# Moving the diagonal, the residual addition and the weight copies of a mixture-of-experts graph network

**Profiler page.** One profiled execution on the slowest core, in us unless ns is written; L12 is line 12 of the kernel. 1 busy time (PEld: TensorE's weight loads), 2 busy tenths in 40 slices (PEclk: granted clock), 3 DMA queues, 4 the chain that ended last, 5 costly groups with the idle time before them and its releaser, 6 DMA issues. The chain is left out here.

```text
span 1656.4 us, 19039 instructions
## 1 busy us (share of the span) xinstructions
PE 1380.0 (83%) x6644; PEld 1135.0 (69%) x6644; DVE 894.7 (54%) x1215; ACT 495.5 (30%) x927; POOL 254.6 (15%) x239
## 2 busy tenths in 40 slices
PE   4887775988864899876899999999979999779638
PEld 3666654777753667655788888887858888579627
DVE  7677756666545944935444222246664444434474
ACT  3998962444432212123113111131131000012200
POOL 2112115344412623720000000000000000000000
PEclk9989987999985989987999999999989999879859
DMA  5111114655425665726666533346566444180002
GB/s 181 44 58 46 40 55 138 238 188 170 154 102 210 243 228 177 262 98 240 223 213 223 197 134 134 134 170 227 190 221 208 134 134 146 49 345 1 0 13 111
DMA packets 103234, 251.69 MB, mean 152 GB/s; under 512 B 7420, under 2 KB 47102, under 8 KB 95844
## 3 DMA queue, kind: packets, MB, share of 16 engines
q1 hardware_dynamic: 84708, 223.99, 38.7%
q0 software_dynamic: 4032, 14.68, 2.5%
q10 hardware_dynamic: 14400, 11.80, 2.1%
HBM read 160.91 MB, written 89.53 MB: 151 GB/s over the span
## 5 line engine op out<-in xcount | busy, mean ns | idle before, releaser
L170 PE MATMUL sage_ps_own<-w_sage,sage_feat_t 128*128 128x512 f32 x1920 | 451.6, 395 | 7.3 <-DVE sage_feat_t L1843 3.7
L170 PEld LDWEIGHTS sage_ps_own<-w_sage,sage_feat_t 128*128 128x128 f32 x1920 | 364.3, 191 | 84.4 <-DMA sage_feat_t<-nodes_t_dram 4.4
L2135 PE MATMUL sage_ps_sum<-neighbours,sage_counts 128*128 128x512 f32 x800 | 187.6, 393 | 0.0
L2135 PEld LDWEIGHTS sage_ps_sum<-neighbours,sage_counts 128*128 128x128 f32 x800 | 150.9, 190 | 31.2
L170 PE MATMUL attend_ps_h<-hidden,attend_weights 128*128 128x512 f32 x600 | 162.7, 422 | 3.0 <-DVE attend_weights L869 3.0
L568 ACT ACTIVATE gh_steps<-gh_iota,gh_step_at 128x128 f16<-128x128 f16 x500 | 148.8, 390 | 13.3 <-issue 13.3
L170 PE MATMUL gh_ps_h<-w_gnn,gh_normed_t 128*128 128x512 f32 x480 | 129.0, 421 | 9.0 <-POOL w_gnn L354 3.8
L170 PEld LDWEIGHTS attend_ps_h<-hidden,attend_weights 128*128 128x128 f32 x600 | 116.2, 201 | 28.1 <-issue 3.4
L170 PEld LDWEIGHTS gh_ps_h<-w_gnn,gh_normed_t 128*128 128x128 f32 x480 | 94.7, 204 | 30.1 <-POOL w_gnn L354 4.7
L492 DVE SCALAR_TENSOR_TENSOR gh_row_hot<-gh_row_t,col_id 128x640 f16<-128x640 f32 x100 | 78.6, 848 | 47.0 <-issue 47.0
L170 PE MATMUL expert_ps_y<-expert_w_t,expert_hidden_t 128*128 128x512 f32 x288 | 80.2, 441 | 17.7 <-DVE expert_hidden_t L1423 17.7
(11 more groups left out here) (316 smaller groups left out, 1719.0 us busy)
## 6 DMA issues: line engine op xcount, KB each, us to landing
w_raw<-in_L_ffn_W SPq DMA_DIRECT2D x16, 2048.0 KB, 8.7
sage_feat_t<-nodes_t_dram SPq DMA_DIRECT2D x30, 1024.0 KB, 5.9
sage_counts_raw<-turned_dram SPq DMA_DIRECT2D x20, 640.0 KB, 3.9
sage_x<-x_dram SPq DMA_DIRECT2D x20, 512.0 KB, 6.4
x_dram<-sage_x SPq DMA_DIRECT2D x20, 512.0 KB, 3.5
nodes_t_dram<-sage_feat_t SPq DMA_DIRECT2D x10, 1024.0 KB, 6.1
nodes_t_dram<-sage_out_t SPq DMA_DIRECT2D x10, 1024.0 KB, 4.1
y_dram<-attend_zero SPq DMA_DIRECT2D x36, 256.0 KB, 4.9
```

The costliest lines, as they stand in the source:

```text
L170: last = pe.matmul(out[:, a:b], left(l, k), right(r, k)[:, a:b], start=start and n == 0, stop=stop and n == 2)
L2135: last = pe.matmul(ps_sum[:, a:a + HALF], left[:, j, :], nodes[:, j, r, a:a + HALF], start=start, stop=stop)
```

**Timings so far.**

| what | value |
|---|---|
| time, median of 3 runs | 1657.93 us (1657.31 to 1664.5) |
| the profiled execution's own time | 1658.17 us |
| its span in the profile | 1656.4 us |
| busy: PE / PEld / DVE / ACT / POOL | 1380.0 / 1135.0 / 894.7 / 495.5 / 254.6 us |
| stretch 345 to 514 us (attention): PE / DVE / ACT / POOL busy | 132.53 / 93.68 / 65.15 / 56.14 us of 169 |
| stretch 640 to 720 us (experts): PE / DVE / ACT / POOL busy | 70.63 / 57.44 / 14.66 / 42.04 us of 80 |

**Computes.**

```python
# graph attention (1250 nodes, 1024 features), after h = layernorm(x) @ W
al, ar = h @ a_l, h @ a_r
e = jnp.exp(-leaky_relu(al[src] + ar[dst], 0.1))
rowsum = segment_sum(e, src)
h_prime = segment_sum(e[:, None] * h[dst], src) / (rowsum[:, None] + EPS)
x = x + elu(h_prime)
# mixture of 8 experts, W1 1024x512, W2 512x1024, on f = layernorm(x)
probs = softmax(f @ w_gate + b_gate)
route_p, route_idx = max(probs), argmax(probs)
y = relu(f @ W1[e] + b1[e]) @ W2[e] + b2[e]      # for every expert e
x = x + y[route_idx] * route_p[:, None]
```

**Modification.** In attention, `diag` is made by ACT instead of DVE, one tile further ahead, and `left` comes after step 1 of a tile instead of step 0. POOL adds `above` to `x` before it weighs the next tile, and weighs one tile ahead instead of two. In the expert phase the high copies of both weights move from POOL to ACT, W1 gets two homes in SBUF so that it is prepared two experts ahead, the result `y` of a tile is evicted and stored in the next tile's turn (with an empty first tile), the weight loads are issued by POOL instead of SP, and the biases are prepared in fewer steps.

```diff
-            def diagonal(t):
-                if t >= 2:
-                    dve.wait_ge(s_left, t - 1)
-                dve.tensor_scalar(diag[:, t % 2, :], g.ident[:], g.sides[:, t, 0:1], None, ALU.mult).then_inc(s_diag, 1)
-
...
-            diagonal(0)
-            diagonal(1)
...
-                if t == 0:
-                    diagonal(2)
...
-                if t + 2 < T and t:
-                    diagonal(t + 2)
...
-            for t in (0, 1):
-                weigh(t)
-                add_up(t)
+            weigh(0)
+            add_up(0)
             for t in range(T + 2):
                 if 1 <= t <= T:
                     add_above(t - 1)
-                if t + 2 < T:
-                    weigh(t + 2)
-                    add_up(t + 2)
+                if t + 1 < T:
+                    weigh(t + 1)
+                    add_up(t + 1)
...
+
+            def diagonal(t):
+                if t >= 2:
+                    act.wait_ge(s_left, t - 1)
+                act.activation(diag[:, t % 2, :], g.ident[:], ACT.Copy, scale=g.sides[:, t, 0:1]).then_inc(s_diag, 1)
 
...
+            diagonal(0)
+            diagonal(1)
...
+            diagonal(2)
...
+                if t + 3 < T:
+                    diagonal(t + 3)
...
+                between = {1: [], 2: [], 4: [], 5: [], 7: [], 9: []}
...
-                    between[0].append(lambda: left(t + 2))
+                    between[1].append(lambda: left(t + 2))
...
-    B = 2 * X
...
-        w1_t = sb("w1_t", [P, 2, K, M], F32R)
...
-            sp.dma_start(b1_raw[0:B:2, :], b1[:, :]).then_inc(s_b_raw, 16)
-            sp.dma_start(b1_raw[1:B:2, :], b1[:, :]).then_inc(s_b_raw, 16)
-            sp.dma_start(b2_raw[0:B:2, :], b2[:, :]).then_inc(s_b_raw, 16)
-            sp.dma_start(b2_raw[1:B:2, :], b2[:, :]).then_inc(s_b_raw, 16)
+            sp.wait_ge(s_zero, 3)
+            for at in (0, 32):
+                sp.dma_start(b1_raw[at:at + X, :], b1[:, :]).then_inc(s_b_raw, 16)
+                sp.dma_start(b2_raw[at:at + X, :], b2[:, :]).then_inc(s_b_raw, 16)
...
-            def load_weights(e):
-                sp.wait_ge(s_w1, K * e)
-                sp.dma_start(w1_raw[:], w1[e].rearrange("(k p) m -> p k m", p=P)).then_inc(s_w1_raw, 16)
-                sp.wait_ge(s_w2, KM * e)
-                sp.dma_start(w2_raw[:], w2[e].rearrange("(k p) d -> p k d", p=P)).then_inc(s_w2_raw, 16)
...
-                if e + 1 < X:
-                    load_weights(e + 1)
...
-                    sp.reg_add(loads, loads, 1)
-                    sp.wait_ge(s_turn, loads)
+                    sp.reg_add(nth, nth, 1)
+                    sp.reg_add(after, after, 1)
+                    sp.wait_ge(s_y_taken, nth)
+                    store_y()
+                    sp.wait_ge(s_turn, after)
                     load_rows(ahead)
                     sp.reg_add(tile, tile, 1)
                     sp.reg_add(to, to, P)
-                    sp.wait_ge(s_y_taken, loads)
-                    sp.dma_start(g.y_dram[ds(sp.snap(to, min_val=0, max_val=(S - 1) * P), P), :], y[:]).then_inc(s_y_out, 16)
...
+            pool.memset(b1_raw[:], 0.0).then_inc(s_zero, 1)
+            pool.memset(b2_raw[:], 0.0).then_inc(s_zero, 1)
...
-            pool.wait_ge(s_plan, PLAN)
-            used = pool.alloc_register("used")
-            pool.reg_mov(used, 0)
-            for e in range(1, X):
-                pool.reg_add(used, used, tiles_of(pool, e - 1))
-                pool.wait_ge(s_w1_raw, 16 * e)
-                pool.wait_ge(s_hidden, used)
-                pool.wait_ge(g.always, 1)
-                for k in range(K):
-                    pool.tensor_copy(w1_t[:, 0, k, :], w1_raw[:, k, :]).then_inc(s_w1_high, 1)
-                pool.wait_ge(s_w2_raw, 16 * e)
-                pool.wait_ge(s_y, used)
-                pool.wait_ge(g.always, 1)
-                for k in range(KM):
-                    pool.tensor_copy(w2_t[:, 0, k, :], w2_raw[:, k, :]).then_inc(s_w2_high, 1)
-            pool.free_register(used)
+
+            def load_w1(e):
+                pool.wait_ge(s_w1, K * e)
+                pool.dma_start(w1_raw[:], w1[e].rearrange("(k p) m -> p k m", p=P)).then_inc(s_w1_raw, 16)
+
+            def load_w2(e):
+                pool.wait_ge(s_w2, KM * e)
+                pool.dma_start(w2_raw[:], w2[e].rearrange("(k p) d -> p k d", p=P)).then_inc(s_w2_raw, 16)
+            load_w1(1)
+            load_w2(1)
+            for e in range(2, X):
+                load_w1(e)
+                if e > 2:
+                    load_w2(e - 1)
+            load_w2(X - 1)
...
-            dve.wait_ge(s_rows_high, 1)
-            rows_low()
...
+            bias(dve.tensor_scalar(pair[:], g.row_id[0:B, :], 32.0, -32.0, ALU.is_ge, ALU.mult))
+            bias(dve.tensor_tensor(pair[:], pair[:], g.row_id[0:B, :], ALU.add))
...
+            dve.wait_ge(s_rows_high, 1)
+            rows_low()
...
-            for raw, high, both in ((b1_raw, b1_high, b1_t), (b2_raw, b2_high, b2_t)):
-                bias(dve.tensor_copy(high[:], raw[:]))
-                bias(dve.tensor_tensor(raw[:], raw[:], high[:].bitcast(F32), ALU.subtract))
-                bias(dve.tensor_scalar(raw[:], raw[:], odd[:, 0:1], None, ALU.mult))
-                bias(dve.scalar_tensor_tensor(both[:], high[:].bitcast(F32), odd[:, 1:2], raw[:], ALU.mult, ALU.add))
+            for raw, both in ((b1_raw, b1_t), (b2_raw, b2_t)):
+                bias(dve.tensor_copy(both[:], raw[:]))
+                bias(dve.tensor_tensor(both[32:B, :], raw[32:B, :], both[32:B, :].bitcast(F32), ALU.subtract))
             assert biases[0] == BIASES
             w2_low(0)
+            w1_low(1)
...
+                if e + 2 < X:
+                    w1_low(e + 2)
                 if e + 1 < X:
-                    w1_low(e + 1)
                     w2_low(e + 1)
...
-            for k in range(K):
-                act.activation(w1_t[:, 0, k, :], w1_raw[:, k, :], ACT.Copy).then_inc(s_w1_high, 1)
+            def w1_high(e):
+                if e:
+                    act.wait_ge(s_w1_raw, 16 * e)
+                for k in range(K):
+                    act.activation(w1_t[:, e % 2, 0, k, :], w1_raw[:, k, :], ACT.Copy).then_inc(s_w1_high, 1)
+
+            def w2_high(e):
+                if e:
+                    act.wait_ge(s_w2_raw, 16 * e)
+                for k in range(KM):
+                    act.activation(w2_t[:, 0, k, :], w2_raw[:, k, :], ACT.Copy).then_inc(s_w2_high, 1)
+
+            w1_high(0)
             act.wait_ge(s_turn, 1)
             rows_high()
-            for k in range(KM):
-                act.activation(w2_t[:, 0, k, :], w2_raw[:, k, :], ACT.Copy).then_inc(s_w2_high, 1)
+            w2_high(0)
+            w1_high(1)
...
+                    act.wait_ge(s_y_out, stored)
+                    act.wait_ge(s_y, nth)
+                    act.activation(y[:], ps_y[:], ACT.Copy).then_inc(s_y_taken, 1)
...
-                    act.wait_ge(s_y_out, stored)
-                    act.wait_ge(s_y, nth)
-                    act.activation(y[:], ps_y[:], ACT.Copy).then_inc(s_y_taken, 1)
+                if e + 2 < X:
+                    w1_high(e + 2)
+                if e + 1 < X:
+                    act.wait_ge(s_w2_raw, 16 * (e + 1))
+                    act.wait_ge(s_y, after)
+                    w2_high(e + 1)
+            act.reg_add(stored, stored, 16)
+            act.wait_ge(s_y_out, stored)
+            act.wait_ge(s_y, after)
+            act.activation(y[:], ps_y[:], ACT.Copy).then_inc(s_y_taken, 1)
...
+            pe.wait_ge(s_zero, 1)
+            for a in range(0, D, HALF):
+                last = pe.matmul(ps_y[:, a:a + HALF], zero[:, 0:P], zero[:, 0:HALF], start=True, stop=True)
+            last.then_inc(s_y, 1)
```

More of the change, by code:

```diff
@@ L22 @@
 SBUF_TOP = 229344
-BIASES = 21
+BIASES = 14
 ROUND = 12582912.0
@@ L1161, in _ @@
             for t in range(T):
-                between = {0: [], 2: [], 4: [], 5: [], 7: [], 9: []}
+                between = {1: [], 2: [], 4: [], 5: [], 7: [], 9: []}
                 if t + 1 < T:
@@ L1184, in expert_phase @@
     KM = M // P
-    B = 2 * X
+    B = 32 + X
     w1_raw, w2_raw = g.expert_raw
@@ L1188, in expert_phase @@
         sb, ps, sem = makers(ctx, nc, "expert")
-        w1_t = sb("w1_t", [P, 2, K, M], F32R)
+        w1_t = sb("w1_t", [P, 2, 2, K, M], F32R)
         w2_t = sb("w2_t", [P, 2, KM, D], F32R)
@@ L1212, in expert_phase @@
         b2_raw = sb("b2_raw", [B, D])
-        b1_high = sb("b1_high", [B, M], F32R)
-        b2_high = sb("b2_high", [B, D], F32R)
         b1_t = sb("b1_t", [B, M], F32R)
         b2_t = sb("b2_t", [B, D], F32R)
-        pair_i = sb("pair_i", [B, 1], I32)
         pair = sb("pair", [B, 1])
-        odd = sb("odd", [B, 2])
         chooser = sb("chooser", [B, X, P], F32R)
@@ L1259, in _, with store_y @@
         def _(sp):
-            sp.dma_start(b1_raw[0:B:2, :], b1[:, :]).then_inc(s_b_raw, 16)
```

(66 more changed lines are left out.)

**Predicted.** The prediction took PE to bound both phases, with its short waits and the slower matmuls behind them to be won: 1658 - 26 (attention) - 14 (changes of expert) - 2 (biases) = 1616 us, 1599 to 1636 in 8 of 10 cases.

**After the run.** The edit hardly moved the run time (+0.3%).

The changed kernel takes 1663.85 us (median of 20 runs, 1659.84 to 1672.26) beside 1659.33 us for the kernel before (20 runs, 1653.85 to 1665.33). The ratio is 1.003, with a 95% interval of 1.0019 to 1.0041: a little slower, where 1616 us had been forecast.

A forecast was written before the change was run, and what follows sets the result against it.

The forecast's parts named there:

- forecast 26 us won: Attention: making the diagonal on ACT a tile ahead saves 3.7 us in each of some seven tiles, about 26 us.
- I expect no new wait: Attention: the chain from row sums to normalised rows still fits once the tile shrinks to some 19 us.
- shortens: Attention: POOL adding `above` first, ahead of the next weights, shortens the chain from row sums to normalised rows; no size given.
- 1.53 us a tile of the forecast: Attention: 12 matmuls after the diagonal's wait take 4.59 us, elsewhere 3.06; the 1.53 more would go with the wait.
- forecast 16 us won: Expert phase: 14 us from changes of expert and 2 us from faster biases.
- 14 at the boundaries between experts: Expert phase: less waiting for split weights and fewer slower matmuls at five changes make 20 us, counted as 14 for loading.
- 2 for faster biases: Expert phase: preparing the biases faster saves 2 us.
- the way to a slower time: Expert phase: ACT, in order, waits for late weights, delaying eviction and ReLU; 41 us more, 1673 us; slower by over 0.5%: 0.03.

**Why the prediction was wrong.**

The main cause: in attention the wait that was removed was only the first of two in a tile, so the second took its place (PE's waits for the diagonal, 16.0 us in seven tiles, went, and those for the chosen expert grew from 9.6 us to 24.1); in the expert phase new waits of 15.5 us for the ReLU, with slower matmuls behind them, ate what the boundaries between experts gave.

**Attention, forecast 26 us won: the step that failed is "I expect no new wait".** The forecast took PE's wait for the diagonal out of some seven tiles, with the slower matmuls behind it, and held that the chain from the row sums on would fit the shorter tile. It was right that the diagonal costs PE 2.17 us in a tile and that it can be made on ACT (0.39 us there). But each tile also has a matmul behind step 5, the rank (a row's place among those of its expert), that needs the choice of expert of an earlier tile, and DVE makes that choice only behind the residual sum. PE reaches the rank some 10 us after the row sums; the choice came 13.8 us after them. The kernel before showed this in its next-to-last tile, which makes no diagonal. Its rows are those of PE at the row sums and at the rank:

```profile
443.01 0.36 PE L1154 MATMUL attend_ps_small<-ones,attend_total 128*128 128x1 f32 x2
...
456.85 0.39 PE L1134 MATMUL attend_ps_small<-chosen,attend_before 128*128 128x8 f32 x2 [3.86 <-DVE chosen L911]
```

There PE waited 3.86 us for the choice, as much as the forecast meant to save in every tile. The diagonal's wait had hidden this in the others.

From the row sums to the rank matmul it took 13.1 us in the changed kernel (385.66 to 398.77), 14.2 with POOL's old order put back, and 11.9 with POOL held until the residual sum was done; PE came after 10.2 in each. The addition of x first did start the residual sum 3.5 us earlier (5.9 us after the row sums instead of 9.4), but it also put POOL's weighing right beside that sum, which then took 3.85 us instead of 1.22. So the prediction's argument that the addition, done first, "shortens" the chain was right by 3.5 us and missed the 2.6 that the collision gave back. That collision, taken away by a single added wait, is worth 16 to 17 us: 1647.6 us (beside 1660.5 for the kernel before). With POOL's old order the kernel took 1673.8 us (beside 1662.2). Nor would the chain have had room to spare without POOL beside it: in the changed kernel's last tile, where POOL weighs nothing, the rank could start 10.2 us after the row sums (477.71 to 487.90), just when PE comes to it in the tiles before.

**The slower matmuls, 1.53 us a tile of the forecast.** They did not belong to the diagonal. They stood behind the diagonal where PE had waited 2.17 us for it, and in the changed kernel behind the rank, where PE had waited 2.9: the next 12 matmuls took up to 5.47 us there, 4.59 in a tile whose granted clock was 0.62 of full speed, and 3.05 in the one tile where it stayed at 1.00; the mean of the attention products went from 422 to 430 ns.

**Experts, forecast 16 us won (14 at the boundaries between experts, 2 for faster biases): the 14 was mis-sized.** In the profiles the stretch went from 225.5 to 224.2 us. The part on the boundaries held: copies at 1046 ns on ACT as estimated, PE's wait for the split hidden values from 17.7 to 2.5 us, and tiles at 14.37 us through a change of expert. What failed is what ACT's new place costs: the sum had nothing for it, and it came to 15.5 us of waits. ACT works in order and stands before copies whose weights have not landed, with the ReLU behind them. The timeline of ACT in the first tile after the change:

```profile
551.88 4.27 ACT L1438 ACTIVATE expert_w_t<-w_raw 128x512 fp32r<-128x512 f32 x8 [9.65 <-DMA w_raw<-in_L_ffn_W]
556.06 1.00 ACT L1465 ACTIVATE expert_y<-expert_ps_y 128x1024 f32<-128x1024 f32 x1
556.96 0.58 ACT L1467 ACTIVATE expert_hidden<-expert_ps_hidden 128x512 f32<-128x512 f32 x1
```

ACT waited 9.65 us for W1 of expert 1, copied it for 4.27, evicted the empty first tile and only then made the ReLU, for which PE had stood 6.19 us. The prediction named this as the way to a slower time, at all seven changes of expert; it came in four tiles, at the start and at a one-tile expert later. With only an eighth of W1 and a quarter of W2 loaded for experts 1 to 7 the kernel took 1639.9 us (beside 1660.5 for the kernel before); with W1 prepared one expert ahead instead of two, 1653.2 us (beside 1662.2). So of the 24 to 25 us that short loads give back, 11 to 14 are the order at the start; the rest goes with loads that don't land in time behind experts of one tile.

**The start of the expert phase, forecast 2 us won by faster biases.** The wait for the biases (2.6 us) went, but the first product began 16.8 us after the phase's first matmul instead of 14.7: on DVE the expert masks (2.88 us) now lie ahead of the low part of the first rows, for which PE waits 4.4 us instead of 2.4.

**What stays open.** The measured loss of 4.5 us is small beside what was not won, and isn't settled to the last microsecond. Four profiles with the new attention, unaltered, took 258.8 to 264.2 us for it, two with the old 257.9 and 258.8. The graph convolution, which no kernel here changes, took 706.4 us in the one profile of before and 708.7 to 713.2 in the seven others; one profile of each can't tell chance from an after-effect. The two gains, 16 to 17 us from the added wait and 24 to 25 from short loads, were not run together. Two further rivals were not run. The change also moved the weight loads from SP to POOL, and the 14 loads of 2 MB in the phase landed after 11.4 us (median) instead of 8.4; whether the issuer or what ran beside the loads made them later, and so the ReLU, is not shown. And the choice of expert stands behind the residual sum only by DVE's order: in the changed kernel's tile with the row sums at 385.66 us the exponents it needs were there at 392.8 us, 3 us before PE came to the rank, and the choice itself takes 1.4 us.

**What to carry to other kernels.**

Before a wait is priced as a gain, look for a tile in the same trace that already lacks it: its period and its next wait show what will take its place. When work is reordered on GpSimd, list what VectorE runs beside it afterwards, since an operation there that reads SBUF can stop a two-input operation on VectorE for nearly its whole length (2.6 us here). On an engine that works in order, a copy that waits for a load should not stand ahead of the operation that TensorE needs next, and preparing one step further ahead is paid for at the start.

**What the hardware showed that was not expected.**

A VectorE operation with two inputs in SBUF stood still for nearly the whole of a GpSimd operation that had started 0.18 us earlier: the residual sum ended 1.07 us after POOL's weighing did (394.35 and 395.42), at 3.85 us instead of 1.23, in eight of ten tiles; in the last two, where POOL weighs nothing, it took 1.23. POOL's next addition then took 2.40 us instead of 1.54. The Trainium skill, page "SBUF — State Buffer", section "Who interferes with whom", says that a VectorE instruction with two SBUF inputs contends with a GpSimd instruction that reads SBUF, and that the pair of ports is an exclusive lock; the trace agrees (3.85 against 1.23 us).

One-input operations were not alike: with POOL held until the residual sum was done, the statistics beside the weighing kept their 0.69 us, while a tensor-scalar operation on 128x8 elements went from 0.29 to 1.39 us beside POOL's addition. The same section of the Trainium skill says that a tensor-scalar operation can take the shared pair when its operands meet the conditions of a two-port mode, and that an instruction with one SBUF input outside the two-port modes does not contend; these two numbers agree with both, though no run here shows the mode. With POOL's copies gone, DVE's weight subtractions fell from 1800 to 1219 ns and from 887 to 687.
